# ZCA whitening of a group-normalized tensor: float32 Gram sums of raw samples in 32-wide column tiles, normalization in the 8x8 algebra

## The diff under test

The core's data is now four tiles of 16 samples x 8 channels, two for each whitening group. TensorE turns the raw float32 blocks as they land. The Gram sum is kept per sample: a block of 128 rows is cut into four quads of 32 rows (four samples), and each is multiplied by itself in a 32-wide column tile, with a 33rd column of ones that gives the row sums. Means, variances and the normalization of the Gram sums are worked out afterwards, on 8x8 blocks. The application is one float32 product for 392 columns of a 32-row quad, in a tile of 32 rows by 32 columns, eight such products a step, and two read-outs of PSUM into a separate output buffer. The row statistics, the fp16 parts and GpSimd's share of them are gone. The identity matrix and the constants are loaded from ScalarE's queue.

```diff
+NT = 4
+SAMPLES = P // CG
+COLS_ALL = NT * HW
+LOADS = [[512, 512, 1024, 1088], [1536, 1600], [1536, 1600], [1536, 1024, 576]]
...
+BLOCK = P
+BLOCKS = 4
+TURNS_A_TILE = 7
+TURNS = NT * TURNS_A_TILE
...
+QUAD = 32
+QUADS = P // QUAD
+IN_QUAD = QUAD // CG
+RUN = HW // QUADS
+HALF = RUN // 2
+Step = namedtuple("Step", "tile pair half")
+STEPS = [Step(t, pair, half) for t in range(NT) for pair in range(2) for half in range(2)]
+STEP_COLS = 2 * HALF
...
+    copy 1 3 5 mask 0 ap 0 comp 0 copy 7 9 11 13 mask 1 ap 1 comp 1 ds 0 dq 0 sums 0 square 0 var 0 dev 0 devrow 0
+    first 0 rec 0 first 1 quot 0 second 0 heron 0 second 1 rate 0 rated 0 spread 0 1 devrate 0 init 0
+    pivot 0.0 update 0.0 pivot 0.1 update 0.1 pivot 0.2 update 0.2 pivot 0.3 update 0.3 pivot 0.4 update 0.4
+    mask 2 ap 2 comp 2 pivot 0.5 update 0.5 pivot 0.6 update 0.6 pivot 0.7 update 0.7 rows 0
+    mask 3 ap 3 comp 3 ds 1 dq 1 pick 0 sum 0 base 0 amat 0 1
+    sums 1 square 1 var 1 dev 1 devrow 1 first 2 rec 1 first 3 quot 1 second 2 heron 1 second 3 rate 1 rated 1
+    spread 2 3 devrate 1 init 1
+    pivot 1.0 update 1.0 pivot 1.1 update 1.1 pivot 1.2 update 1.2 pivot 1.3 update 1.3 pivot 1.4 update 1.4
+    pivot 1.5 update 1.5 pivot 1.6 update 1.6 pivot 1.7 update 1.7 rows 1 pick 1 sum 1 base 1 amat 2 3
+    fin 17 19 21 23 25 27 29 31
...
+    copy 0 2 4 6 8 10 12 14 15 root 0 copy 16 17 mu 0 z 0 1 copy 18 19 20 21 22 23 24 25 26 27 root 1 shift 0
+    fin 0 1 mu 1 z 2 3 fin 2 3 4 5 6 7 8 9 10 11 12 13 14 15 shift 1 fin 16 18 20 22 24 26 28 30
...
+    turn 0 1 2 3 gram 0 1 turn 4 5 gram 2 3 turn 6 7 gram 4 5 turn 8 9 gram 6 7 turn 10 11 gram 8 9 turn 12 13
+    gram 10 11 turn 14 15 gram 12 13 turn 16 17 stat 0 gram 14 15 turn 18 19 gram 16 17 mu 0 cov 0
+    turn 20 21 flat 0 mupp 0 gram 18 19 turn 22 23 gram 20 21 turn 24 25 gram 22 23 turn 26 27 gram 24 25
+    gram 26 27 root 0 stat 1 shift 0 warm 12 step 0 mu 1 cov 1 step 1 flat 1 mupp 1
+    step 2 3 4 5 6 7 warm 60 root 1 shift 1 step 8 9 10 11 12 13 14 15
...
+        turned_buf = sb("turned_buf", [P, TURN_SLOTS, BLOCKS, QUADS, QUAD + 1])
...
+        ps_ring = ps("ps_ring", [P, TURN_BANKS, 512])
         ps_gram = ps("ps_gram", [P, GROUPS, 512])
-        ps_stat = ps("ps_stat", [P, 512])
...
+            def mask(t):
+                dve.wait_ge(gram_done, TURNS_A_TILE * (t + 1))
+                dve.wait_ge(short_landed, 16)
+                dve.tensor_tensor(masked[:, t], s_gram(t)[:, 0:QUAD], k_("mask"), ALU.mult).then_inc(chain[t // 2], 1)
+            def compress(t):
+                dve.wait_ge(chain[t // 2], AFTER["mask_" + ab(t)])
+                dve.tensor_reduce(gc[:, t // 2, :, t % 2], masked[:, t].rearrange("p (m g j) -> p g j m", g=2, j=GN), AX.X,
+                                  ALU.add).then_inc(chain[t // 2], 1)
+            def own_means(t):
+                dve.tensor_scalar(a_pp[:, t // 2, t % 2:t % 2 + 1], s_gram(t)[:, QUAD:], 0.5 / HW, None,
+                                  ALU.mult).then_inc(chain[t // 2], 1)
...
+            def variances(g):
+                dve.wait_ge(chain[g], AFTER["square"])
+                dve.scalar_tensor_tensor(out=v4[:, g], in0=m_all[:, g, 1], scalar=0.25 * GN_EPS, in1=m_sq[:, g], op0=ALU.add,
+                                         op1=ALU.subtract).then_inc(chain[g], 1)
...
+            def reciprocal_root(g):
+                dve.wait_ge(root_done, g + 1)
+                dve.reciprocal(rec[:, g], root[:, g]).then_inc(chain[g], 1)
+            def quotient(g):
+                dve.wait_ge(chain[g], AFTER["rec"])
+                dve.tensor_tensor(quot[:, g], v4[:, g], rec[:, g], ALU.mult).then_inc(chain[g], 1)
...
+            def spread_rows(t):
+                g = t // 2
+                dve.wait_ge(chain[g], AFTER["rated"])
+                dve.tensor_tensor(spread[:, t],
+                                  k_("sel_c").unsqueeze(2).unsqueeze(3).broadcast_to([P, CG, 2, GN]),
+                                  rated[:, g, :, t % 2].unsqueeze(1).broadcast_to([P, CG, 2, GN]),
+                                  ALU.mult).then_inc(chain[g], 1)
...
+            def a_matrix(t):
+                g = t // 2
+                dve.wait_ge(chain[g], AFTER["base"])
+                dve.scalar_tensor_tensor(out=a_mat[:, t], in0=base[:, g].rearrange("p m i -> p (m i)"),
+                                         scalar=rate[:, g, 4 + t % 2:5 + t % 2], in1=k_("ident32"), op0=ALU.mult,
+                                         op1=ALU.add).then_inc(chain[g], 1)
+            def finish(e):
+                dve.wait_ge(applied, e // 2 + 1)
+                dve.wait_ge(shift_made, STEPS[e // 2].tile // 2 + 1)
+                dst, src, bias = step_ends(e)
+                dve.tensor_scalar(dst, src, bias, None, ALU.add).then_inc(finished["dve"], 1)
...
             def turn(q):
-                u = TURNS[q]
-                wait_made(pe, low_made, "low", u.tile, u.piece)
+                u = turn_of(q)
+                at = 0
+                for i, n in enumerate(LOADS[u.tile]):
+                    if at < u.lo + u.blocks * u.rows and u.lo < at + n:
+                        pe.wait_ge(x_landed[u.tile][i], 16)
+                    at += n
                 if q >= TURN_BANKS:
                     wait_made(pe, turn_copied, "copy", q - TURN_BANKS)
-                bank = ps_turn[q % TURN_BANKS].bitcast(F16).rearrange("p (b a k c) -> p b a k c", b=4, a=2, k=2)
                 for b in range(u.blocks):
-                    lo = u.px + b * P
-                    n = min(P, u.rows)
-                    for part, buf in enumerate((h_buf, l_buf)):
-                        ins = pe.transpose(bank[0:n, b, :, part, :], cols(buf, u.tile, lo, lo + n), ident16[:])
+                    lo = u.lo + b * BLOCK
+                    ins = pe.transpose(ps_ring[0:u.rows, q % TURN_BANKS, b * P:(b + 1) * P],
+                                       cols(x_buf, u.tile, lo, lo + u.rows), k_("ident"))
                 ins.then_inc(turned, 1)
             def gram(q):
-                u = TURNS[q]
-                g = TILES[u.tile].group
+                u = turn_of(q)
                 wait_made(pe, turn_copied, "copy", q)
+                if u.lo == 0 and u.tile >= 2:
+                    pe.wait_ge(chain[0], AFTER["ap_" + ab(u.tile)])
                 for b in range(u.blocks):
-                    for half in range(2):
-                        pair = turned_buf[0:u.rows, q % TURN_SLOTS, b, half]
-                        ins = product(s_gram[g], pair.rearrange("p k c -> p (k c)"), pair[:, 0, :], start=q == FIRST_TURN[g] and b == 0 and half == 0,
-                                      stop=q == LAST_TURN[g] and b == u.blocks - 1 and half == 1)
+                    for c in range(QUADS):
+                        rows = turned_buf[0:u.rows, q % TURN_SLOTS, b, c]
+                        ins = product(s_gram(u.tile)[c * QUAD:(c + 1) * QUAD], rows[:, 0:QUAD], rows,
+                                      q % TURNS_A_TILE == 0 and b == 0, q % TURNS_A_TILE == TURNS_A_TILE - 1)
                 ins.then_inc(gram_done, 1)
-            def keep_warm(count, n):
-                if n < GROUPS:
-                    if n == 0:
-                        pe.wait_ge(gram_step, 1)
-                    bank = ps_gram[:, n]
-                else:
-                    wait_made(pe, finished, "fin", n - PIECE_SLOTS)
-                    bank = ps_piece[n % PIECE_SLOTS][:, 0]
-                for _ in range(count):
-                    product(bank[:, 2 * P:3 * P], ident16[:], ident16[:])
-            def spread_factors(g):
-                first, last = OF_GROUP[g][0], OF_GROUP[g][-1] + 1
-                for t in OF_GROUP[g]:
-                    wait_made(pe, diag_made, "diag", t)
-                product(s_rw[g], k_("bmask"), diag[:, first:last].rearrange("p t c -> p (t c)")).then_inc(rw_joined, 1)
...
+            def sample_sums(g):
+                pe.wait_ge(chain[g], AFTER["dq"])
+                pe.wait_ge(widened, 2)
+                if g == 1:
+                    pe.wait_ge(mupp_copied, 1)
+                sums = s_sums[g].rearrange("p (k n) -> p k n", k=2)
+                product(sums[:, :, 0:16], own_sample[:], moving[:, g])
+                product(sums[:, :, 16:24], own_half[:], moving[:, g, :, 0:8], True, False)
+                product(sums[:, :, 16:24], own_half[:], moving[:, g, :, 8:16], False, True).then_inc(summed, 1)
...
             def apply(n):
-                u = PIECES[n]
-                t = u.tile
-                pe.wait_ge(hi_ready, t + 1)
-                if n in (0, 1):
-                    for q in range(len(TURNS) - TURN_BANKS, len(TURNS)):
+                s = STEPS[n]
+                pe.wait_ge(chain[s.tile // 2], AFTER["amat_" + ab(s.tile)])
+                if n < 2:
+                    for q in range(TURNS - TURN_BANKS, TURNS):
                         wait_made(pe, turn_copied, "copy", q)
-                if n == 2:
```

(165 more changed lines are left out.)

710 lines of the change are left out of this document (270 added, 440 removed).

## The program it belongs to

```python
# x: (32, 128, 56, 56) float32
def gn(v, G=32, eps=1e-5):            # per sample, four channels a group
    m, s = mean and variance over (4 channels, 56, 56)
    return (v - m) / sqrt(s + eps)

def zca(x, weight, bias, groups=16):  # eight channels a group
    xc = xf - mean(xf, axis=1)        # xf: (128, 32*56*56)
    cov = einsum('gim,gjm->gij', xg, xg) / M + 1e-4 * eye(8)
    e, v = eigh(cov)
    proj = v @ diag(rsqrt(e)) @ v.T
    return (proj @ xg) * weight + bias

out = x + zca(gn(x), weight, bias)
```

## Where the time went without the edit

| what | us |
|---|---|
| median of three runs (lowest, highest) | 90.29 (89.74, 90.92) |
| span of the profiled execution, slowest core | 88.2 |
| spans of the eight cores | 86.4 to 88.2 |
| TensorE busy | 62.6 |
| VectorE busy | 61.2 |
| ScalarE busy | 45.0 |
| GpSimd busy | 37.1 |
| HBM read, written | 6.80 MB, 6.42 MB |

### Profiler output for the unedited kernel

The page is one execution under the profiler, slowest core; times in us unless marked ns, Lnnn a source line. Parts: engine busy times, 40 slices in busy tenths (PEclk is TensorE's granted clock), DMA queues, the critical chain, the costliest instruction groups (busy, mean ns, idle before and its releaser), DMA issues.

```text
span 88.2 us, 2390 instructions; the slowest of 8 cores (86.4 to 88.2 us)
## 1 busy us (share of the span) xinstructions
PE 62.6 (71%) x722; PEld 50.4 (57%) x722; DVE 61.2 (69%) x202; ACT 45.0 (51%) x70; POOL 37.1 (42%) x47
## 2 busy tenths in 40 slices
PE   0000266699989580999893799979989999999500
PEld 0000264699975470999892687878955567555100
DVE  0134373989899999927999999995978856325400
ACT  0000014723916804687996049565169998674700
POOL 3000210999988992299099905530150005300000
PEclk9999999999999999759999859999999999999998
DMA  0979999999960000000000000000002999879992
GB/s 2 221 146 276 301 324 298 338 333 307 316 218 15 0 4 0 7 0 0 11 4 0 0 0 7 0 0 0 7 0 112 372 354 349 307 268 366 361 357 77
DMA packets 5051, 13.37 MB, mean 151 GB/s; under 512 B 688, under 2 KB 1968, under 8 KB 5040
## 3 DMA queue, kind: packets, MB, share of 16 engines
q1 hardware_dynamic: 5040, 13.23, 46.3%
HBM read 6.80 MB, written 6.42 MB: 150 GB/s over the span
## 4 chain that ended last, share of the span: by engine, by line
PE 54%; DVE 12%; issue 11%; DMA 9%; ACT 5%; SPq 3%; DVEq 0%; ACTq 0%
PE ps_gram L751 22%; PE ps_pair L780 12%; PE ps_pair L751 12%; DMA x_buf<-x 9%; PE ps_stat L751 6%; DVE bn L496 4%; DVE l_buf L353 3%; SPq L395 2%; DVE var L511 2%; ACT x_buf L727 2%; PE ps_solve L751 2%; ACT L685 1%; ACT turned_buf L701 1%; DVE y_add L530 1%; DVE vareps L515 1%
## 5 line engine op out<-in xcount | busy, mean ns | idle before, releaser
L496 DVE BATCH_NORM_STATS2 bn<-x_buf 128x6 f32<-128x392 f32 (+1 forms) x30 | 16.7, 578 | 8.1 <-DMA x_buf<-x 7.9
L780 PE MATMUL ps_pair<-ident,h_buf 128*128 128x128 f16 (+2 forms) x102 | 16.0, 238 | 4.8 <-ACT turned_buf L701 2.6
L701 ACT COPY turned_buf<-ps_pair 128x512 f32<-128x512 f32 (+2 forms) x27 | 13.5, 535 | 6.4 <-PE ps_pair L780 6.3
L345 ACT ACTIVATE h_buf<-x_buf,y_add,y_mul 128x1024 f16<-128x1024 f32 (+4 forms) x10 | 14.1, 1428 | 3.9 <-DVE y_add L530 3.9
L340 POOL TENSOR_SCALAR y_buf<-x_buf,y_mul,y_add 128x1024 f32<-128x1024 f32 (+4 forms) x9 | 13.2, 1472 | 6.8 <-DVE mv L504 3.6
L780 PE MATMUL ps_pair<-ident,l_buf 128*128 128x128 f16 (+2 forms) x102 | 16.0, 238 | 0.0
L353 POOL TENSOR_TENSOR l_buf<-y_buf,h_buf 128x512 f16<-128x512 f32 (+2 forms) x12 | 14.9, 1265 | 1.3 <-ACT h_buf L345 1.3
L780 PEld LDWEIGHTS ps_pair<-ident,h_buf 128*128 128x128 f16 (+2 forms) x102 | 11.0, 109 | 6.4 <-issue 5.8
L751 PE MATMUL ps_gram<-ident 128*128 128x128 f16 x162 | 13.9, 249 | 0.0
L353 DVE TENSOR_TENSOR l_buf<-y_buf,h_buf 128x512 f16<-128x512 f32 (+1 forms) x12 | 13.8, 1171 | 0.2
L751 PEld LDWEIGHTS ps_gram<-ident 128*128 128x128 f16 x162 | 12.7, 119 | 0.3
(11 more groups left out here) (85 smaller groups left out, 92.0 us busy)
## 6 DMA issues: line engine op xcount, KB each, us to landing
out<-x_buf SPq DMA_DIRECT2D x14, 392.0 KB, 3.5
x_buf<-x SPq DMA_DIRECT2D x4, 784.0 KB, 12.0
x_buf<-x SPq DMA_DIRECT2D x6, 392.0 KB, 15.8
x_buf<-x SPq DMA_DIRECT2D x4, 196.0 KB, 4.3
out<-x_buf SPq DMA_DIRECT2D x4, 196.0 KB, 3.5
cst<-const SPq DMA_DIRECT2D x1, 202.0 KB, 11.4
cst<-const SPq DMA_DIRECT2D x1, 168.0 KB, 5.7
wb<-scale_bias SPq DMA_DIRECT2D x1, 2.0 KB, 7.2
```

The costliest lines, as they stand in the source:

```text
L345: return act.activation(cols(buf, t, lo, hi), cols(x_buf, t, lo, hi), ACT.Identity, bias=y_add[:, t:t + 1], scale=y_mul[:, t:t + 1])
L496: dve.bn_stats(bn[:, t, b, :], cols(x_buf, t, lo, lo + BN[t])).then_inc(bn_done, 1)
L701: act.copy(dst, src).then_inc(turn_copied["act"], 1)
L780: ins = pe.transpose(bank[0:n, b, :, part, :], cols(buf, u.tile, lo, lo + n), ident16[:])
```

## Measured

The kernel now needs 4.1% more time.

| | us |
|---|---|
| kernel before, four runs beside those of the change | 90.61 (89.74 to 91.19) |
| kernel after, four runs | 94.55 (94.09 to 95.93) |
| after over before, 95% interval | 1.041 (1.033 to 1.050) |
| span of the profiled execution after, slowest core | 92.8 |
| that execution's own time | 94.59 |

The change made the kernel 4% slower. The forecast was 83 us, in a range of 75 to 96 us, and a faster kernel. Some executions of every kernel here are slower because the cores of one die run at a lower clock; the ratios and intervals are those of the other executions, and where only one of these was left, no ratio is given.

What follows compares the result with a forecast made beforehand. TensorE was taken to set the pace until the Gram sums, then a serial path to the stores: 51 + 9 + 7.3 + 2.3 + 13 = 82.6 us of span. Predicted 83 us, range 75 to 96; faster by over 2% at 0.70.

Steps and rivals of the forecast that it cites:

- TensorE sets the pace until the Gram sums are done: Before the solve: what is left is TensorE's, its transposes and Gram products; turns begin when the first block lands, near 11 us.
- 98 transposes at 0.13 us and 784 small Gram instructions at 0.034 us: TensorE's work up to the Gram sums: 13 us plus 27 us, so the sums end near 51 us, not 61.
- The normalization behind the sums: Between Gram sums and solve: some 20 small VectorE operations, a square root and three trips through TensorE, about 9 us.
- The elimination takes 7.3 us: The solve of group 1, after the normalization: stays as before, 7.3 us from its start to its last operation.
- Then 2.3 us to the factors: After the solve's last operation, before group 1's stores: 2.3 us until the factors are there.
- Ten us for the stores of group 1 and 3 us around them: The kernel's end: 3.2 MB of group 1 at 329 GB/s, 10 us, with 3 us of latency around them.
- 83 us for the kernel from a span of 82.6 us: Whole kernel: the terms add to 82.6 us of span, and 83 us is predicted as its time.

## Looking back

### Why the prediction was wrong

**The main cause of the slowdown is TensorE's own order: group 1's finished factors wait for it.** The forecast was a faster kernel of 83 us; it took 94.55 us, 1.041 times the kernel before. The elimination of group 1 ended at 67.3 us, and the product that joins its result ran at 76.3 us, behind the last steps of group 0's application and a block of 60 products that nobody reads (5.6 us at half clock). With those 60 alone left out the kernel took 91.28 us, 1.002 times the kernel before instead of 1.041. With the join also moved ahead of the last two steps of group 0 it took 89.05 us, 0.982 times. Both edits touch TensorE's list alone; the second also moved one small product, group 1's shift, by one step.

Point by point:

- *TensorE sets the pace until the Gram sums are done, and turns can begin near 11 us.* Right in the main; the slowest core's first long run of turns starts at 10.3 us, and the chain of waits until the last sum is mostly TensorE's. It also holds a stop of 5.0 us in which TensorE neither worked nor waited for anything that the profile shows.
- *98 transposes at 0.13 us and 784 small Gram instructions at 0.034 us, 40 us, so that the sums end at 51 us.* The end was right (the mask reads the last sum at 51.5 us), what lies under it was not. The 100 transposes do take 0.13 us each at full clock (1.02 us for eight). But two Gram turns, 64 instructions in the program, take 0.69 us there, 0.011 us each and not 0.034; the 800 of them are 9 us and not 27. The work at full clock was 22 us, and it took 41 us: one stop of 5.0 us in the middle of a run of products, transposes at half clock (1.90 us for eight) in 20 to 31 and 41 to 48 us, the joins of group 0's normalization, and waits for copies. Two errors of 18 and 19 us cancelled, by luck.
- *The normalization behind the sums adds about 9 us.* Right: 8.9 us from the mask to the start of the elimination.
- *The elimination takes 7.3 us from its start to its last operation.* Right: 6.9 us to the end of that operation. In the kernel before it is 7.0 us to its start and 7.3 us to its end.
- *Then 2.3 us to the factors.* **This is the step that failed.** From the end of the elimination to the first product of group 1's application it took 11.1 us. The term covers the small operations themselves, which took 2.2 us from the join's start at 76.27 us, and leaves out where the join stands in TensorE's list, which was in the diff: steps 2 to 7 and the block of 60 stand before it. 8.8 of the 10.2 us between the 82.6 us of the sum and the span of 92.8 us are this.
- *Ten us for the stores of group 1 and 3 us around them.* Slightly too little, 14.4 us. TensorE's steps at half clock come every 1.3 us.
- *83 us for the kernel from a span of 82.6 us.* The two are not the same quantity: the time was 1.8 us above the span in the profiled execution (94.59 and 92.8 us), and 2 us in the kernel before. The sum gives some 84.5 us.
- *TensorE's clock* had no term of its own at all. In the last stretch it is worth up to 2.8 us until the last read-out: on cores whose clock was back at full the second half took 9.5 to 9.7 us, on those at half 12.3 to 12.4 us. In the spans less is left of it, 90.9 to 91.1 us against 91.0 to 92.8 us, as the stores then set the end. When the 32x32 products were swapped for full-array float32 products with the identity, twice the streaming and no whitening, the clock was 1.00 instead of 0.50, and the last eight steps took 10.77 instead of 10.79 us. So it was the tiled products that left the clock low, by their form or by their weights, which were swapped together. The Trainium skill, "TensorE: Matmul & The Clock Gate", Part 1, says that the gate gives either half or full rate and nothing between; in all these windows the levels are 0.50 and 1.00, and a value between is a window with both.

In the trace the gain of 10.2 us is thus accounted for: 6.5 us went to the normalization behind the sums, which was foreseen, and 8.9 us to the wait for the join, which was not. Putting the order right gave back about 5.4 of these 8.9 us (from 1.041 to 0.982 times the kernel before). Where the other 3.5 us stayed was not measured. Open as well is what the stops in TensorE's stream during the input cost. Issuing half of the input later only moved them (0.65 us at the first and 5.63 us at the second place, instead of 4.98 us at the first), and with the 60 products left out as well the kernel took 92.1 us, against 91.28 us with the input as it was. That they are the engine's instructions coming late behind the input fits where they stand and how they moved; it is argued, not shown.

### What to carry to other kernels

Before a term is put down as "so many small operations until the result", find the place of each of its products in its engine's list, and add up what stands ahead of it there at the clock of that stretch: an engine that works in order makes a result wait that has been ready for 9 us. A block of unread products kept for the clock belongs into a real wait, never ahead of a join on the path. And small array tiles should be costed at half clock until a trace shows otherwise; here, at that clock, they were twice as good in columns and no better in time than the full array.

### What the runs showed of the hardware

- A step of eight float32 products in 32x32 tiles, all at once, took 1.3 us at a granted clock of 0.50, which stayed there from 60 to 72 us with TensorE busy for 87% of the time; two full-array float32 products over the same output (with the identity as weights) took the same 1.3 us at 1.00. On core 0, where the clock was 1.00 when the tiled steps began, it stayed there for 7 us of them, a step every 0.97 us.
- Six full-array fp16 products after each such step, a third of TensorE's time, did not raise the clock: 0.50 from 60 us to the end. A block of 60 in one run, 5.6 us, did raise it, on the slowest core from 75.3 to 78.7 us, of which 0.3 us were application, and on core 0 for 7 us of application.
- TensorE stopped in the middle of runs of small products, at the same instruction on all eight cores: 2.1 to 5.0 us with DMA full. At 36 to 38 us, with DMA idle, six cores stopped for 0.5 to 1.1 us. What causes the stops is not shown.
- Two Gram turns (64 instructions of 33 columns in 32-wide tiles) took 0.69 us at full clock and 1.15 to 1.21 us at half; eight float32 transposes of the full array 1.02 and 1.90 us.
- At the start the record of the granted clock says 1.00, but the first eight transposes at 10.3 us took 1.94 us, the time they have at 0.50. In this trace the level in that row can't be relied on before its first change.
